# A two-pass attention: distance between its passes, and the number of transfers that carry its row maxima

### What is the reference?

```python
h = _layernorm(x, axis=-1) * (1 + ca) + sa
q, k, v = jnp.split(h @ W_qkv_v.T @ W_qkv_u.T, 3, axis=-1)      # 16 heads of 8
scores = jnp.einsum('bhtd,bhsd->bhts', q, k) * scale
attn = jax.nn.softmax(scores, axis=-1)
y = jnp.einsum('bhts,bhsd->bhtd', attn, v)
x = x + ga * (y @ W_o_v.T @ W_o_u.T)
...
# then an FP4-quantized feed-forward, a second block with linear
# attention (16 heads of 64) and 8 experts
```

### What does the change do?

The second pass begins with the first pass's unit 14, not unit 16. The high and low parts of the maxima are laid out with the parity of the head outermost, so that both rows of one half of the stacks go in one transfer: two transfers for each group of maxima, where there were four.

```diff
-S2_FROM = 16
+S2_FROM = 14
...
-        NMB, NMT = sb("NMB", [P, ROUNDS, NT // 2, 2, GH], BF16), sb("NMT", [8, 2, TH], BF16)
+        NMB, NMT = sb("NMB", [P, ROUNDS, NT // 2, 2, 2, GH // 2], BF16), sb("NMT", [8, 2, TH], BF16)
...
                 sp.wait_ge(S["nmT_ready"], g + 1)
-                for r in range(2):
-                    for b in range(2):
-                        sp.dma_start(QS[64 * b + MROW + r:64 * b + MROW + r + 1, GH // 2 * (g % NG):GH // 2 * (g % NG + 1), g // NG * TH:(g // NG + 1) * TH],
-                                     NMT[GH * r + GH // 2 * b:GH * r + GH // 2 * (b + 1), g % 2, :]).then_inc(nm_in[g], 16)
+                for b in range(2):
+                    sp.dma_start(QS[64 * b + MROW:64 * b + MROW + 2, GH // 2 * (g % NG):GH // 2 * (g % NG + 1), g // NG * TH:(g // NG + 1) * TH],
+                                 NMT[GH * b:GH * (b + 1), g % 2, :]).then_inc(nm_in[g], 16)
...
                 if g >= 2:
-                    act.wait_ge(nm_in[g - 2], 64)
+                    act.wait_ge(nm_in[g - 2], 32)
...
-                high, low = (NMB[:, g, :, r].rearrange("p i (b j) -> p i b j", b=2) for r in range(2))
+                high, low = (NMB[:, g, :, :, r, :] for r in range(2))
...
                     ins = nc.tensor.transpose(bank[7][0:8, i * 64:(i + 1) * 64].bitcast(BF16),
-                                              NMB[:, g, i].rearrange("p r h -> p (r h)"), identb[:, :])
+                                              NMB[:, g, i].rearrange("p b r j -> p (b r j)"), identb[:, :])
...
                 if p % 8 == 0:
-                    pe.wait_ge(nm_in[r], 64)
+                    pe.wait_ge(nm_in[r], 32)
```

### What does the profiler show before the change?

The page is one execution under the profiler, slowest core; times in us unless marked ns, Lnnn a source line. Parts: engine busy times, 40 slices in busy tenths (PEclk is TensorE's granted clock), DMA queues, the critical chain, the costliest instruction groups (busy, mean ns, idle before and its releaser), DMA issues.

```text
span 281.8 us, 4680 instructions; the slowest of 8 cores (276.9 to 281.8 us)
## 1 busy us (share of the span) xinstructions
PE 239.3 (85%) x1686; PEld 174.9 (62%) x1687; DVE 211.1 (75%) x506; ACT 139.3 (49%) x260; POOL 108.4 (38%) x106
## 2 busy tenths in 40 slices
PE   1789988988887878167879999999979989899993
PEld 0443433334435743045658879898969989789992
DVE  7787789999984989999999856684962444558554
ACT  2437776888874546234555472654412323262320
POOL 6714181000020004689989994987650000100000
PEclk9999999999997999859999999999986999999999
DMA  5999300000000000000000000000000000000000
GB/s 115 248 290 306 103 1 4 1 3 1 3 0 2 2 0 0 0 1 2 0 0 2 1 2 0 2 0 0 2 0 2 1 2 0 0 1 20 1 0 22
DMA packets 9847, 8.06 MB, mean 29 GB/s; under 512 B 3488, under 2 KB 8672, under 8 KB 9824
## 3 DMA queue, kind: packets, MB, share of 16 engines
q1 hardware_dynamic: 9392, 7.74, 10.4%
q10 hardware_dynamic: 432, 0.02, 0.1%
HBM read 7.46 MB, written 0.26 MB: 27 GB/s over the span
## 4 chain that ended last, share of the span: by engine, by line
PE 59%; DVE 20%; POOL 7%; ACT 6%; issue 4%; DMA 2%; SPq 1%; ACTq 0%; DVEq 0%; POOLq 0%
PE bank L1057 51%; PE bank L1302 3%; POOL left L529 3%; DVE fsum L929 2%; ACT right L617 2%; DVE right L756 2%; DVE xn L792 2%; POOL left L533 1%; DVE NM L828 1%; DMA left<-in_L_attn_W_o_u 1%; PE bank L1355 1%; DVE fmin L922 1%; DVE fmax L923 1%; DVE right L744 1%; POOL left L520 1%
## 5 line engine op out<-in xcount | busy, mean ns | idle before, releaser
L1057 PE MATMUL bank<-right 128*32 128x256 f32 (+3 forms) x495 | 52.7, 356 | 6.2 <-DVE NM L828 2.2
L828 DVE TENSOR_REDUCE NM<-bank 128x1 f32<-128x512 f32 x64 | 40.6, 683 | 6.8 <-PE bank L1057 6.8
L1057 PEld LDWEIGHTS bank<-right,left 128*128 128x128 f32 x320 | 39.0, 199 | 6.0 <-DVE left L936 3.6
L1057 PEld LDWEIGHTS bank<-right 128*32 128x32 f32 (+2 forms) x496 | 20.0, 102 | 35.4 <-DVE NM L828 10.3
L1057 PE MATMUL bank<-right,left 128*128 128x65 f32 x320 | 39.7, 281 | 1.9 <-DVE left L936 1.9
L617 ACT ACTIVATE right<-bank 128x512 f32<-128x512 f32 x64 | 34.6, 593 | 7.8 <-PE bank L1057 7.5
L529 POOL TENSOR_TENSOR left<-left,frec 128x1024 f32<-128x1024 f32 x16 | 30.6, 1910 | 4.4 <-DVE frec L930 4.3
L1057 PE MATMUL bank<-right,w 128*128 128x256 f32 x128 | 30.6, 382 | 0.3 <-DVE right L1023 0.3
L661 ACT ACTIVATE left<-left 128x1024 f32<-128x1024 f32 x16 | 16.9, 1058 | 25.0 <-POOL left L522 25.0
L1023 DVE TENSOR_TENSOR right<-right,bank 128x256 f32<-128x256 f32 x32 | 13.3, 421 | 18.0 <-ACT right L706 17.9
L706 ACT ACTIVATE right<-bank 128x256 f32<-128x256 f32 x32 | 12.2, 384 | 27.0 <-PE bank L1057 22.2
(11 more groups left out here) (209 smaller groups left out, 413.8 us busy)
## 6 DMA issues: line engine op xcount, KB each, us to landing
w<-in_L_ffn_W SPq DMA_DIRECT2D x2, 1024.0 KB, 11.4
left<-in_L_attn_Wq SPq DMA_DIRECT2D x1, 512.0 KB, 5.7
left<-in_L_attn_Wk SPq DMA_DIRECT2D x1, 512.0 KB, 6.9
wv<-in_L_attn_Wv SPq DMA_DIRECT2D x1, 512.0 KB, 5.3
wo<-in_L_attn_Wo SPq DMA_DIRECT2D x1, 512.0 KB, 6.7
right<-NMT SPq DMA_DIRECT2D x32, 1.0 KB
left<-in_L_wmod SPq DMA_DIRECT2D x1, 384.0 KB, 6.8
xin<-in_L_attn_x SPq DMA_DIRECT2D x1, 256.0 KB, 3.7
```

The costliest lines, as they stand in the source:

```text
L828: nc.vector.tensor_reduce(NM[:, i, h:h + 1], bank[u % 3][:, :], AX.X, ALU.max, negate=True).then_inc(S["s1_red"], 1)
L1057: return nc.tensor.matmul(o, l, r, start=start, stop=stop)
```

### How fast was the old version?

| what | value |
|---|---|
| time, median of 3 runs | 283.84 (283.25 to 309.56) |
| time of the profiled execution | 283.51 |
| its span (slowest core; all cores 276.9 to 281.8) | 281.8 |
| TensorE matmul busy | 239.3 (85%) |
| VectorE busy | 211.1 (75%) |
| ScalarE busy | 139.3 (49%) |
| GpSimd busy | 108.4 (38%) |
| first pass maxima, VectorE, L828, 64 times | 40.6 in all, 683 ns each |
| exponentials, ScalarE, L617, 64 times | 34.6 in all, 593 ns each |

### What was predicted before the run?

The prediction took VectorE to set the pace between 42 and 74 us. Plus 2.7 us in the loop, with minus 0.8 and about plus 1 in the tail, gave plus 2.9 us: 286.7 us, range 283.0 to 290.0.

### Did it help?

Run time went up by 2.1%.

The changed kernel takes 289.48 us, median of 4 runs (289.14 to 290.19), against 283.72 us for the kernel before in the same comparison. The ratio is 1.0212 (95% interval 1.0184 to 1.0240), so it is about 6.0 us slower (283.72 times 0.0212). That the kernel is slower is clear of the noise; whether it is slower by more than 2% is not. A ratio leaves out the runs in which the cores of one die ran slower than the others, so it can differ a little from the quotient of the two medians.

A forecast was written before the change was run, and what follows sets the result against it.

The forecast's parts named there:

- the wait on bank 7: In each group, `maxima_turn` must wait until `divide0` has read bank 7 after both maxima; TensorE stands 0.7 us.
- The loop's term: Five groups of the loop: VectorE idles about 0.7 us each, some 0.2 of it idle before; plus 2.7 us.
- The tail's term: After the loop: minus 0.8 us for shorter work, about plus 1 us for the last `maxima_turn` waiting for `divide0`.
- the last wait: In the tail, the last `maxima_turn` waits for `divide0` behind a quantization step; about plus 1 us.
- The credit: In the tail, two fewer `s2` units and half a `pv`; minus 0.8 us.
- The transfers' term: Sync queue: the last transfer starts 1.2 us earlier, `s2` wants maxima about 1.5 us earlier; the two cancel.
- The strongest counter-case: In the loop, the stall falls into VectorE's earlier slack, leaving only the shorter tail: 283.0 us; no separate chance given.

### Why was the prediction wrong?

The forecast was 286.7 us, 2.9 us slower; measured were 289.48 us and about 6.0 us. The direction and the main cause were right, the size was half of it. The term of the tail failed, and the term of the loop was too small.

**The main cause is the wait on bank 7.** `maxima_turn` and `group` share bank 7 in the order of the list. With the second pass two units earlier, `group` falls one pair ahead of `maxima_turn`, so TensorE must wait until VectorE's `divide0` has read the bank, and `divide0` stands behind both maxima of the pair. The changed kernel has six such waits, 4.6 us in all. With `group` and `divide0` alone moved two units later, so that `maxima_turn` goes first again, they vanish and the kernel takes 285.39 us, a ratio of 1.0057 and not 1.0212: 4.4 of the 6.0 us. TensorE cannot pass the wait by: the `s2` and `pv` behind it do not touch bank 7 and still stand. The Trainium skill (TensorE: Matmul & The Clock Gate, "The mechanism") calls matmuls strict FIFO; in this trace the next matmuls start after the waiting transposes in every group.

**The loop's term was too small.** The loop is the five groups from the third to the last of the eight splittings of maxima. The prediction gave a wait of TensorE of 0.7 us in each group, VectorE idle for 0.7 us where some 0.2 was idle before, and plus 2.7 us in all. The wait was right: 0.67 us. But VectorE idles for 0.91 us, where it had idled for 0.31. The prediction gave TensorE 1.7 us from the transposes to the next `s1` and left out that VectorE can start only when that `s1` has run; from the transposes to VectorE's next maximum it is 1.96 us. The period grew from 5.97 to 6.65 us. On two cores whose clock was full from 36 to 44 us (before, core 2: 276.9 us; after, core 1: 282.5 us) the five groups grew from 29.86 to 33.27 us, by 3.4 us.

**The tail's term failed.** The prediction took 0.8 us off for two `s2` units and half a `pv` that leave the tail, and put 1 us on for the last wait: plus 0.2. Measured on the same two cores: 13.92 to 16.20, plus 2.28 us. Both parts were off. The credit hardly exists: with `group` and `divide0` two units later, the tail has the two units fewer and no wait for `divide0`, and takes 13.85 us, 0.07 less than before. That VectorE's quantization steps take that time back is argued from one wait; the first transposes of the weights, which in the kernel before found the quantized weights ready, stand for them in that run:

```profile
80.69 0.63 PE L1142 MATMUL bank<-ident,left 128*128 128x128 f32 x4 [0.61 <-DVE left L758]
```

From these 13.85 us, the wait ahead of the last transposes (1.19 us) makes 14.70 us on four cores: plus 0.85, near the forecast of about 1. On the other four the tail takes another 1.5 us, and there the granted clock falls 1.3 to 1.8 us after the wait has ended; the prediction had nothing for that. The stretches of one of them (the first number is the length; the columns behind the length are busy time and count of TensorE, its weight loads, VectorE, ScalarE and GpSimd, then the granted clock):

```profile
78.00:79.00 1.00, 0.44 (x4) 0.23 (x4) 0.96 (x4) 0.07 (x1) 0.00 (x0) 1.00 0.00 0
79.00:80.00 1.00, 1.00 (x10) 0.47 (x12) 0.97 (x2) 1.00 (x4) 0.00 (x0) 1.00 0.00 0
80.00:81.00 1.00, 1.00 (x16) 0.26 (x8) 1.00 (x1) 0.61 (x2) 0.00 (x0) 0.66 0.01 2
81.00:82.00 1.00, 1.00 (x8) 0.83 (x4) 0.01 (x1) 0.00 (x0) 0.00 (x0) 0.50 0.01 2
82.00:83.00 1.00, 1.00 (x7) 0.37 (x7) 0.42 (x1) 0.03 (x1) 0.00 (x0) 0.50 0.00 0
83.00:84.00 1.00, 1.00 (x6) 0.69 (x6) 0.00 (x0) 1.00 (x2) 0.00 (x0) 0.64 0.00 0
```

0.50 is the lower level, 1.2 GHz. Four transposes that take 0.66 us on a core at full clock take 1.05 us here, and VectorE is idle from 81 to 82 and from 83 to 84 us. The tail is 16.20 to 16.27 us on these four cores and 14.67 to 14.70 us on the others, which have the same wait, so the fall goes with 1.5 us. In the kernel before, every core has its full clock from 78 to 84 us, and with the last transposes put ahead of their `group` all eight tails are alike (14.16 to 14.19 us; that kernel also has the weight and quantization steps one unit earlier). How much of the kernel's time the fall makes isn't settled: the kernel with the last transposes put ahead took 287.99 us (ratio 1.0181 against 1.0212, 0.9 us for wait and fall together), as the slowest core is not always one of the four. Behind the tail the cores differ as much in the kernel before (190.3 to 194.8 us) as in the changed one (190.4 to 195.2 us).

**The ramp, where the second pass begins, added almost nothing.** The prediction had no term for it. In the changed kernel the first `s2` waits for the eviction of the last setup product:

```profile
36.47 0.82 PE L1056 MATMUL bank<-right 64*128 64x256 bf16 x8 [0.46 <-ACT gates L582]
```

Before, two units of `s1` stood between the setup and that `s2`, and the wait was not seen. (The constant that sets the distance moves three setup steps, among them that of the gates, two units earlier as well.) But from the end of the second splitting of maxima to the end of the third, a core at full clock takes 7.63 us with the distance 14, and 7.50 to 7.53 us with the distance 16: plus 0.1 us. From start to start of these splittings it looks like 1 us (6.65 to 7.63 us), only because in the kernel before the cast of the third one takes 1.03 us instead of 0.17, up to the end of a GpSimd instruction. What VectorE loses by its late scores in the one kernel it loses in that cast in the other; why the cast is held is not shown.

The three terms on those two cores, 3.41 for the loop, 2.28 for the tail and 0.12 us for the ramp, less 0.2 us that the second core gained ahead of the ramp and behind the tail, give the 5.6 us between their spans. The slowest cores of the two profiled runs give the same picture: 3.4, 2.1 and 0.1 us, and 0.4 us ahead and behind, together the 6.0 us between 281.8 and 287.8 us. Against the forecast of plus 2.9 us, the 5.8 us of the three terms have 0.7 us more in the loop, 0.7 us for the credit that did not come, 1.5 us with the fall of the clock and 0.1 us in the ramp, less some 0.15 us by which the last wait was taken too high.

**The transfers' term held.** The prediction said that the 1.2 us won by two issues fewer is used up by needing the stacks one pair earlier. With the transfers merged and the distance kept at 16 the kernel takes 283.55 us (ratio 1.0008); with the distance 14 and four transfers it takes 295.25 us and TensorE waits 6.0 us for the stacks; with both, 0.2 us. From the start of the second transfer to the landing the changed kernel takes 1.87 us, as before with the fourth (1.90). The Trainium skill (DMA: Bandwidth & Descriptors, "Anatomy of one DMA") gives a fixed part of about 2.0 us for transfers on GpSimd's path; these go by the sync queue, and this trace, at 1.87 us, lies near it.

**The strongest counter-case** was that the wait falls into slack that VectorE had in the pair, with 283.0 us. It had 0.31 us of slack there, and the new wait made that 0.91 us.

### What carries over to other kernels?

When a stream of work is shifted against another, look at each buffer that both use in turn: the shift can swap their order, and a wait that was free on one side becomes a round trip through the engine that reads the buffer. Before taking credit for shorter work on one engine, look for what the next step on it waits for from another. A latency that leaves the path and a start that moves up by as much are one change and not two: here the merged transfers alone gave nothing, and the earlier start without them cost 12 us. And when a stage is timed from one marking instruction to the next, look at the length of the mark itself: it can hide a wait, and here it moved 0.9 us from one stage into another.

### What was not expected of the hardware?

After a wait of TensorE of 1.19 us, behind some shorter ones, the granted clock fell to 0.50 (1.2 GHz) for about three us on four of eight cores that run the same program, 1.3 to 1.8 us after the wait had ended and while TensorE was busy again. The other four had the same wait and kept their clock.

At the ramp the clock falls in the kernel before as well: between 36 and 44 us three of its eight cores show a granted clock between 0.54 and 0.94. On two of them it costs nothing that can be seen (7.54 and 7.55 us for the stage, against 7.50 to 7.52 on the other five), on the third 0.7 us (8.24). In the changed kernel it costs the four cores that have it 0.7 to 1.3 us (8.30 to 8.96 against 7.63 us).

A cast of 128x8 elements on VectorE took 0.99 to 1.04 us instead of 0.17 us on the five other cores of the kernel before, and on four cores with the merged transfers alone, and each time it ended 0.02 to 0.03 us after a GpSimd instruction on 128x1024 elements. Whether the one holds up the other was not tried.
